# Four stacked graph layers on eight cores: adjacency and x loaded in two halves, with the engines' lists reordered

## The chip, the cores and the metric

The kernel runs on the 8 cores of one Trainium2 chip. Each core takes 8 of the 64 graphs and runs the same program on them; nothing is exchanged between the cores. The metric is device time in microseconds of the slowest core.

## The reference

For each of 64 graphs with 128 nodes and 256 features (x is 64 x 128 x 256, adj is 64 x 128 x 128, all fp32), four graph layers follow one another. After each of them the rows are normalised:

```python
# layer 0: hypergraph convolution twice, with relu and a layer norm between, plus x
H = (adj != 0); w = adj's first row
P = Dn[:, None] * (H @ (Be[:, None] * H.T))      # Dn = 1 / (H @ w), Be = 1 / column sums of H
h = relu(P @ (x @ W1.T) + b1)                    # 512 wide
y = P @ (layer_norm(h) @ W2.T) + b2 + x
# layer 1: graph attention: leaky relu scores, mask where adj <= 0.5, softmax, product, elu
# layer 2: GCN: tanh(norm(adj) @ (x @ W) + b)
# layer 3: attention over nodes: q, k, v of x, w = q . (adj @ k) / 16, softmax, weights times v
# before the next layer: subtract the row's mean, divide by its standard deviation
```

## The kernel before

A core's 8 graphs are four groups of two (GROUP = 2, NG = 4). Every step is a small function of a group: px:2 is the step px for group 2. The program is written by hand for the five engines. For each engine the order of its steps is one list in the source (PE_ORDER, DVE_ORDER, ACT_ORDER, POOL_ORDER), and an engine works its list strictly from front to back. Steps wait for one another by semaphores alone, so a step whose input is not there holds up everything behind it in the same list. SyncE issues all transfers from one queue.

The steps that matter here, group by group:

- VectorE: HT_of (adj != 0, counts, and Binv, lines 559 to 565), D_inv (Dinv and the degree, 568 to 577), PT_of (the matrix P, transposed, 583), mask_of (588), px_low and the other low parts (593), v0 to v3 (each with row statistics, 617 to 620), norm0 to norm3 (one of the two graphs of a group, 627), uz (708 to 713). Once for all: loops (needs diag), W1_low (553), W2_sum (524, 526), W2_center (531, 532) and smask_cols (543), which waits for nodemask.
- ScalarE: S_of (783), x2_of (2x, for the residual, 821), W1_high (746), gamma_W2 and beta_W2 (753, 759), px_high and the other high parts (788), r_of (829), r_high, r_sq, adjTm_of (815), ATd_of (807), e_exp (869), wh_scaled (877), tanh (890), the other half of norm0 to norm3 (908).
- GpSimd: HTB_of (971), AT_of, deg_rsqrt, xb_of (2x + b2, waits for b2 and nodemask, 999), beta_sum (942, 944), W2_low (948), r_low_back, sq_sum (1004, 1006), h_rstd, and scale0 to scale3 (1017 to 1022), which make the rstd of each norm.
- TensorE: Dn_cols (335), S_product (346), D_rows (354), px (363), h (290, 24 matmuls), y (389, 24 matmuls), ss (396), py (403), x1T and x3T (412), wh (290), wh1_rows (434), hp (443), nx (453), agg (290), z (472), u and v (290), wrow (498), pcols (503). Once for all: wa_product (312), W2_sums (303, 305), qk_product (323). warm (298) is a matmul on a constant tile whose result nobody reads.

Products in fp32r are made of a high and a low part of each operand, three matmuls for one. So h:0 needs px_high:0, px_low:0, W1_high and W1_low; and y:0 needs W2_high and W2_low, which start from W2_sums.

Before, adj (512 KB for a core) is one transfer with one semaphore and so is x (1 MB). The order of issue is adj, diag, b1, x, W1, gamma, beta, W2, b2, nodemask, and then the weights of the later layers.

Of the kernel before, what the change touches and what calls it, by code (L numbers as in the profile page):

```python
# [1093 lines left out]
```

## Time and profile before

| | us |
|---|---|
| median of 3 timed runs (117.74, 118.38, 124.7) | 118.38 |
| the profiled execution | 117.13 |
| its span on the slowest core, core 3 | 115.1 |
| spans of the other cores | 113.6 to 114.9 |

Shares of the span on core 3: TensorE busy 80%, VectorE 65%, ScalarE 60%, GpSimd 60%. The span runs from the first to the last instruction of a core; the 2.0 us between span and time lie around it. In what follows, times are microseconds from the start of the span. Numbers of lines are those of the kernel before.

### The profile page before, as it was taken

To read this page: it belongs to the slowest core of one execution; us is meant where nothing else is said; L and a number is where in the kernel's file an instruction comes from. 1 tells how busy PE (TensorE), PEld (TensorE's weight loads), DVE (VectorE), ACT (ScalarE), POOL (GpSimd) and SP (SyncE) were. 2 spreads that over 40 slices of the span, in tenths; PEclk is the share of its full clock that TensorE was granted. 3 is DMA by queue.
4 is the path that set the end of the run, shared out by engine and by line. 5 is a ranking of instruction groups with operands and counts; after the bars stand their busy time and mean duration, and the time that the engine had idled before them with its cause. 6 is when DMAs were issued, how large, how long until landed. Compare 5 with 4: busy or idle time off the path is not lost.

```text
span 115.1 us, 2074 instructions; the slowest of 8 cores (113.6 to 115.1 us)
## 1 busy us (share of the span) xinstructions
PE 92.4 (80%) x636; PEld 84.2 (73%) x636; DVE 74.8 (65%) x255; ACT 69.3 (60%) x167; POOL 69.5 (60%) x120
## 2 busy tenths in 40 slices
PE   5479959998999999989982957967699999998000
PEld 4168949797999999979952947747698998996000
DVE  1187565266016738849388459688999997999740
ACT  4000499969943969459688288985797535451240
POOL 2046203998968989886869934468787444322350
PEclk9999999999999999999999599999999999999975
DMA  1987869300000000000000000000000000002222
GB/s 57 173 278 245 203 153 335 118 0 0 0 0 0 9 0 3 0 0 6 0 0 0 0 0 0 3 0 0 0 6 0 0 3 0 6 0 83 101 93 91
DMA packets 5339, 5.65 MB, mean 49 GB/s; under 512 B 1104, under 2 KB 4432, under 8 KB 5200
## 3 DMA queue, kind: packets, MB, share of 16 engines
q1 hardware_dynamic: 5328, 5.52, 16.9%
q8 instruction: 5, 0.08, 0.3%
q14 instruction: 6, 0.05, 0.1%
HBM read 4.47 MB, written 1.05 MB: 48 GB/s over the span
## 4 chain that ended last, share of the span: by engine, by line
POOL 22%; PE 19%; issue 15%; DMA 10%; DVE 10%; POOLq 9%; ACT 5%; SPq 5%; DVEq 1%; ACTq 0%
DMA nmask<-in_nodemask_t 10%; PE ps L290 7%; POOLq L1005 4%; POOL rstd L1019 4%; POOL VY L1004 3%; PE ps L389 2%; DVE X L627 2%; POOL xb L999 2%; PE ps L443 2%; POOL r_lo L953 2%; DVE VY L695 2%; POOL VY L1006 2%; PE ps L453 2%; POOL hrstd L1012 2%; POOLq L1018 2%
## 5 line engine op out<-in xcount | busy, mean ns | idle before, releaser
L788 ACT ACTIVATE FT_hi<-ps 128x512 fp32r<-128x512 f32 x16 | 9.5, 593 | 7.6 <-PE ps L412 4.0
L908 ACT ACTIVATE X<-VY,nmr,rstd 128x256 f32<-128x256 f32 x16 | 9.6, 598 | 7.3 <-POOL nmr L1022 7.2
L617 DVE BATCH_NORM_STATS2 bn<-VY 128x6 f32<-128x256 f32 x32 | 12.0, 416 | 2.6 <-POOL VY L988 1.6
L593 DVE TENSOR_TENSOR FT_lo<-ps,FT_hi 128x512 fp32r<-128x512 f32 x16 | 10.8, 678 | 2.7 <-ACT FT_hi L788 2.6
L1019 POOL TENSOR_TENSOR rstd<-vare,neg_half 128x2 f32<-128x2 f32 x16 | 11.1, 696 | 2.3
L1017 POOL TENSOR_TENSOR vare<-mv,eps 128x2 f32<-128x2 f32 x16 | 3.6, 225 | 13.1 <-DVE mv L620 13.0
L290 PE MATMUL ps<-FT_hi,w_hi 128*128 128x256 f32 x32 | 9.3, 291 | 1.4 <-DVE w_lo L553 1.4
L389 PE MATMUL ps<-w_hi,r_hi 128*128 128x258 f32 x32 | 9.7, 302 | 0.0
L290 PE MATMUL ps<-wuv_hi,FT_hi 128*128 128x256 f32 x32 | 9.6, 301 | 0.0
L627 DVE TENSOR_SCALAR X<-VY,mv,rstd 128x256 f32<-128x256 f32 x16 | 8.0, 507 | 2.1 <-POOL rstd L1019 2.0
L999 POOL TENSOR_TENSOR xb<-xb,b_row 128x512 f32<-128x512 f32 x4 | 5.1, 1279 | 6.6 <-DMA nmask<-in_nodemask_t 6.6
L389 PE MATMUL ps<-w_lo,r_hi 128*128 128x258 f32 x32 | 9.0, 283 | 0.0
L389 PE MATMUL ps<-w_hi,r_lo 128*128 128x258 f32 x32 | 9.0, 283 | 0.0
L290 PE MATMUL ps<-wuv_hi,FT_lo 128*128 128x256 f32 x32 | 9.0, 281 | 0.0
L290 PE MATMUL ps<-FT_hi,w_lo 128*128 128x256 f32 x32 | 9.0, 281 | 0.0
L290 PE MATMUL ps<-wuv_lo,FT_hi 128*128 128x256 f32 x32 | 9.0, 281 | 0.0
L290 PE MATMUL ps<-FT_lo,w_hi 128*128 128x256 f32 x32 | 9.0, 280 | 0.0
L821 ACT ACTIVATE xb<-X 128x512 f32<-128x512 f32 x4 | 2.5, 624 | 9.3 <-DMA X<-in_x 9.3
L443 PE MATMUL ps<-VY,score 128*128 128x256 f32 x16 | 4.6, 414 | 3.7 <-ACT VY L877 3.7
L988 POOL TENSOR_TENSOR VY<-VY 128x512 f32<-128x512 f32 x4 | 5.2, 1295 | 3.7 <-ACT VY L886 2.1
L290 PEld LDWEIGHTS ps<-FT_hi,w_hi 128*128 128x128 f32 x32 | 6.0, 189 | 1.6 <-issue 1.6
L290 PE MATMUL ps<-wgat_hi,FT_hi 128*128 128x258 f32 x16 | 5.7, 357 | 1.4 <-DVE FT_lo L593 1.4
(148 smaller groups left out, 331.4 us busy)
## 6 DMA issues: line engine op xcount, KB each, us to landing
X<-in_x SPq DMA_DIRECT2D x1, 1024.0 KB, 8.8
raw_w<-in_w_t SPq DMA_DIRECT2D x2, 512.0 KB, 10.1
...
adjT<-in_adj_t SPq DMA_DIRECT2D x1, 512.0 KB, 4.5
raw_qk_t<-in_wqk_t SPq DMA_DIRECT2D x1, 512.0 KB, 7.1
...
raw_gat<-in_gat_w SPq DMA_DIRECT2D x1, 256.0 KB, 10.9
...
```

What stands on the lines that cost most here:

```text
L290: last = mm(dst, left(s, k), right(w, k), start=k == 0 and n == 0, stop=k == KD - 1 and n == len(PARTS) - 1)
L389: mm(ps[:, 2 * g + q, 0:D + 2], R[s][:, g, k, q, :], W2[w][:, k, :], start=k == 0 and n == 0, stop=k == KH - 1 and n == len(PARTS) - 1)
L443: last = mm(rows_of(g, 0)[:, q, :], score[:, g, q, :], Y[:, g, q, :], start=True, stop=True)
L593: T.tensor_tensor(FT[1][:, g, :, :, :], chunks_of(g, bank), FT[0][:, g, :, :, :].bitcast(fp32), ALU.subtract).then_inc(s_ftlo[layer], 1)
L617: T.bn_stats(bn6[:, layer, g, q, :], V[:, g, q, :])
L627: last = T.tensor_scalar(X[:, g, q, :], V[:, g, q, :], mv[:, layer, g, q, 0:1], rstd[:, layer, g, q:q + 1], ALU.subtract, ALU.mult)
L788: A(FT[0][:, g, :, :, :], chunks_of(g, bank), ACT.Copy).then_inc(s_fthi[layer], 1)
L908: A(X[:, g, G - 1, :], V[:, g, G - 1, :], ACT.Identity, scale=rstd[:, layer, g, G - 1:G], bias=nmr[:, layer, g, G - 1:G]).then_inc(s_xna[l ...
L988: P.tensor_tensor(V[:, g, :, :], V[:, g, :, :], Y[:, g, :, :], ALU.add).then_inc(s_v1, 1)
L999: P.tensor_tensor(xb[:, g, :, :], xb[:, g, :, :], b2_row[:].unsqueeze(1).to_broadcast([N, G, D]), ALU.add).then_inc(s_xb, 1)
L1005: pool.drain()
L1019: P.tensor_tensor(rstd[:, layer, g, :], vare[:, layer, g, :], neg_half[:], ALU.pow).then_inc(s_rstd[layer], 1)
```

## The change

The transfer of adj becomes two of four graphs (groups 0 and 1, then groups 2 and 3), each with its own semaphore, and so does x. The order of issue becomes first half of adj, diag, first half of x, b1, W1, second half of adj, second half of x, gamma, beta, W2 and the rest as before. The waits in HT_of, mask_of, adjTm_of, px and x2_of are for the half that holds their group. The four lists hold the same entries in another order; no step is added or dropped.

```diff
-        l_adj = sem("l_adj")
-        l_x = sem("l_x")
+        l_adj = [sem("l_adj_first"), sem("l_adj_rest")]
+        l_x = [sem("l_x_first"), sem("l_x_rest")]
...
-            sp.dma_start(flat_adj[:, :, 0:N], adj_t).then_inc(l_adj, 16)
+            half = NGRAPH // 2
+            sp.dma_start(flat_adj[:, 0:half, 0:N], adj_t[:, 0:half, :]).then_inc(l_adj[0], 16)
             sp.dma_start(diag[:].rearrange("p g q -> p (g q)"), diag_t).then_inc(l_diag, 16)
+            sp.dma_start(flat_x[:, 0:half, :], x[:, 0:half, :]).then_inc(l_x[0], 16)
             sp.dma_start(b1_sb[:], b1_cols).then_inc(l_b1, 16)
-            sp.dma_start(flat_x, x).then_inc(l_x, 16)
             sp.dma_start(raw_w1[:], rows(w1_t)).then_inc(l_w1, 16)
+            sp.dma_start(flat_adj[:, half:NGRAPH, 0:N], adj_t[:, half:NGRAPH, :]).then_inc(l_adj[1], 16)
+            sp.dma_start(flat_x[:, half:NGRAPH, :], x[:, half:NGRAPH, :]).then_inc(l_x[1], 16)
             sp.dma_start(gamma_sb[:], gamma_cols).then_inc(l_w2, 16)
...
-                pe.wait_ge(l_x, 16)
+                pe.wait_ge(l_x[g // 2], 16)
...
-                dve.wait_ge(l_adj, 16)
+                dve.wait_ge(l_adj[g // 2], 16)
...
-                act.wait_ge(l_x, 16)
+                act.wait_ge(l_x[g // 2], 16)
```

The lists, before and after:

```diff
 PE_ORDER
-    warm:0 warm:1 warm:2 Dn_cols:0 S_product:0 Dn_cols:1 warm:3 warm:4 S_product:1 D_rows:0 Dn_cols:2 D_rows:1 px:0
-    px:1 D_rows:2 S_product:2 h:0 warm:5 px:2 wa_product W2_sums Dn_cols:3 h:1 D_rows:3 qk_product y:0 ss:0 S_product:3
-    h:2 px:3 py:0 y:1 ss:1 h:3 py:1 x1T:0 y:2 ss:2 wh:0 x1T:1 wh1_rows:0 py:2 y:3 ss:3 wh:1 x1T:2 wh1_rows:1 py:3 hp:0
-    hp:1 wh:2 x1T:3 wh1_rows:2 wh:3 nx:0 wh1_rows:3 hp:2 agg:0 nx:1 hp:3 agg:1 nx:2 x3T:0 z:0 agg:2 u:0 nx:3 z:1 wrow:0
-    x3T:1 agg:3 u:1 v:0 pcols:0 wrow:1 x3T:2 v:1 z:2 pcols:1 x3T:3 u:2 z:3 u:3 wrow:2 v:2 wrow:3 pcols:2 v:3 pcols:3
+    warm:0 warm:1 warm:2 Dn_cols:0 S_product:0 D_rows:0 S_product:1 Dn_cols:1 px:0 warm:3 D_rows:1 Dn_cols:2
+    S_product:2 px:1 warm:4 D_rows:2 h:0 px:2 warm:5 W2_sums wa_product h:1 Dn_cols:3 qk_product y:0 S_product:3 ss:0
+    D_rows:3 h:2 px:3 py:0 y:1 ss:1 h:3 py:1 x1T:0 y:2 ss:2 wh:0 x1T:1 wh1_rows:0 y:3 ss:3 py:2 wh:1 wh1_rows:1 hp:0
+    py:3 x1T:2 hp:1 wh:2 x1T:3 wh1_rows:2 wh:3 wh1_rows:3 nx:0 hp:2 agg:0 nx:1 hp:3 agg:1 nx:2 x3T:0 agg:2 z:0 u:0 nx:3
+    x3T:1 wrow:0 z:1 agg:3 u:1 v:0 x3T:2 pcols:0 z:2 wrow:1 v:1 u:2 x3T:3 pcols:1 z:3 u:3 wrow:2 v:2 wrow:3 pcols:2 v:3
+    pcols:3
 DVE_ORDER
-    const mask_of:0 loops HT_of:0 HT_of:1 mask_of:1 HT_of:2 D_inv:0 HT_of:3 D_inv:1 PT_of:0 PT_of:1 mask_of:2 D_inv:2
-    px_low:0 W1_low W2_sum PT_of:2 px_low:1 wa_cols W2_center r_low_front:0 D_inv:3 px_low:2 PT_of:3 h_var:0 y_of:0
-    r_low_front:1 v0:0 px_low:3 h_var:1 norm0:0 y_of:1 r_low_front:2 v0:1 smask_cols r_low_front:3 x1_low:0 mask_of:3
...
-    norm2:1 uz:0 nx_low:3 v2_stat:2 x3_low:1 w_max:0 agg_b:3 p_row:0 norm2:2 uz:1 v2_stat:3 w_max:1 x3_low:2 norm2:3
-    p_row:1 v3:0 x3_low:3 uz:2 v3:1 w_max:2 uz:3 p_row:2 w_max:3 norm3:0 norm3:1 p_row:3 v3:2 v3:3 norm3:2 norm3:3
+    const HT_of:0 loops HT_of:1 D_inv:0 PT_of:0 D_inv:1 mask_of:0 HT_of:2 PT_of:1 D_inv:2 HT_of:3 W1_low PT_of:2
+    px_low:0 px_low:1 smask_cols W2_sum mask_of:1 r_low_front:0 W2_center px_low:2 wa_cols D_inv:3 r_low_front:1
+    PT_of:3 h_var:0 y_of:0 v0:0 mask_of:2 px_low:3 norm0:0 h_var:1 y_of:1 r_low_front:2 v0:1 mask_of:3 r_low_front:3
...
+    norm1:3 norm2:1 uz:0 nx_low:3 x3_low:1 v2_stat:2 w_max:0 agg_b:3 p_row:0 norm2:2 uz:1 v2_stat:3 x3_low:2 w_max:1
+    v3:0 norm2:3 p_row:1 uz:2 x3_low:3 v3:1 w_max:2 uz:3 p_row:2 w_max:3 norm3:0 norm3:1 p_row:3 v3:2 v3:3 norm3:2
+    norm3:3
 ACT_ORDER
-    x2_of:0 S_of:0 S_of:1 px_high:0 W1_high x2_of:1 gamma_W2 S_of:2 beta_W2 px_high:1 r_of:0 px_high:2 x2_of:2 r_high:0
-    r_sq:0 W2_high ATd_of:0 adjTm_of:0 GAT_high adjTm_of:1 r_of:1 r_high:1 uv_raw h_mean2:0 S_of:3 r_sq:1 adjTm_of:2
-    px_high:3 r_of:2 r_sq:2 h_mean2:1 r_high:2 norm0:0 ATd_of:1 r_of:3 r_high:3 x2_of:3 x1_high:0 h_mean2:2 norm0:1
-    wh_cols:0 score_of:0 r_sq:3 x1_high:1 e_exp:0 GCN_high wh_scaled:0 h_mean2:3 norm0:2 wh_cols:1 score_of:1 UV_high
-    e_exp:1 x1_high:2 h_neg:0 wh_scaled:1 h_exp:0 norm0:3 wh_cols:2 h_neg:1 x1_high:3 score_of:2 ATd_of:2 h_exp:1
-    norm1:0 e_exp:2 wh_scaled:2 wh_cols:3 nx_high:0 score_of:3 h_neg:2 norm1:1 h_exp:2 e_exp:3 tanh:0 nx_high:1
-    wh_scaled:3 h_neg:3 norm1:2 h_exp:3 norm2:0 nx_high:2 tanh:1 x3_high:0 z_of:0 ATd_of:3 adjTm_of:3 norm1:3 tanh:2
-    norm2:1 nx_high:3 x3_high:1 z_of:1 p_exp:0 tanh:3 norm2:2 x3_high:2 p_cols:0 p_exp:1 norm2:3 p_cols:1 x3_high:3
...
+    S_of:0 ATd_of:0 W1_high x2_of:0 S_of:1 S_of:2 px_high:0 x2_of:1 px_high:1 beta_W2 gamma_W2 r_of:0 r_high:0
+    px_high:2 ATd_of:1 W2_high x2_of:2 adjTm_of:0 r_sq:0 x2_of:3 r_of:1 uv_raw r_high:1 S_of:3 r_sq:1 h_mean2:0 r_of:2
+    px_high:3 r_high:2 adjTm_of:1 h_mean2:1 GAT_high norm0:0 ATd_of:2 r_sq:2 r_of:3 x1_high:0 r_high:3 r_sq:3 h_mean2:2
+    norm0:1 wh_cols:0 x1_high:1 score_of:0 h_mean2:3 e_exp:0 wh_scaled:0 wh_cols:1 score_of:1 GCN_high UV_high e_exp:1
+    norm0:2 wh_scaled:1 h_neg:0 x1_high:2 h_exp:0 h_neg:1 h_exp:1 norm0:3 wh_cols:2 x1_high:3 score_of:2 e_exp:2
+    wh_cols:3 norm1:0 wh_scaled:2 score_of:3 nx_high:0 h_neg:2 h_exp:2 e_exp:3 norm1:1 wh_scaled:3 tanh:0 nx_high:1
+    h_neg:3 norm1:2 h_exp:3 tanh:1 nx_high:2 norm2:0 x3_high:0 ATd_of:3 norm1:3 z_of:0 tanh:2 norm2:1 nx_high:3
+    x3_high:1 z_of:1 p_exp:0 adjTm_of:2 tanh:3 norm2:2 x3_high:2 p_cols:0 norm2:3 p_exp:1 z_of:2 adjTm_of:3 x3_high:3
...
 POOL_ORDER
-    identity HTB_of:0 HTB_of:1 AT_of:0 deg_rsqrt:0 HTB_of:2 deg_rsqrt:1 HTB_of:3 xb_of:0 AT_of:1 AT_of:2 beta_sum
-    xb_of:1 deg_rsqrt:2 r_low_back:0 W2_low sq_sum:0 xb_of:2 r_low_back:1 h_rstd:0 sq_sum:1 AT_of:3 deg_rsqrt:3 GAT_low
...
+    identity AT_of:0 HTB_of:0 HTB_of:1 deg_rsqrt:0 HTB_of:2 deg_rsqrt:1 AT_of:1 deg_rsqrt:2 HTB_of:3 beta_sum
+    r_low_back:0 xb_of:0 W2_low xb_of:1 sq_sum:0 r_low_back:1 AT_of:2 h_rstd:0 sq_sum:1 xb_of:2 r_low_back:2 scale0:0
...
```

## Rows read from the trace of the kernel before

**Rows 1.** Busy time of each engine in one stretch, core 3.

```profile
30.00:50.00 20.00, 20.00 (x165) 19.75 (x164) 10.39 (x27) 13.63 (x31) 17.15 (x26) 1.00 0.01 2
```

**Rows 2.** ScalarE in order of time, core 3: start, duration, line, what.

```profile
11.33 0.63 ACT L821 ACTIVATE xb<-X 128x512 f32<-128x512 f32 x1 [9.33 <-DMA X<-in_x]
11.87 0.79 ACT L783 ACTIVATE S<-ps 128x256 f32<-128x256 f32 x2
...
14.65 1.05 ACT L746 ACTIVATE w_hi<-raw_w 128x1024 fp32r<-128x1024 f32 x1
...
16.12 1.70 ACT L753 ACTIVATE raw_w2c<-raw_w,gamma_sb 128x256 f32<-128x256 f32 x4
```

**Rows 3.** GpSimd in order of time, core 3.

```profile
19.01 1.29 POOL L999 TENSOR_TENSOR xb<-xb,b_row 128x512 f32<-128x512 f32 x1 [6.64 <-DMA nmask<-in_nodemask_t]
...
26.66 2.41 POOL L948 TENSOR_TENSOR w_lo<-raw_w2c,w_hi 128x1032 fp32r<-128x1032 f32 x1 [0.38 <-ACT w_hi L835]
```

**Rows 4.** SyncE's queue in order of time, core 3.

```profile
0.72 0.63 SPq L254 DMA_DIRECT2D adjT<-in_adj_t  x1
...
2.55 0.43 SPq L257 DMA_DIRECT2D X<-in_x  x1
```

**Rows 5.** Transfers: number, size, us from issue to landing, core 3.

```profile
adjT<-in_adj_t SPq DMA_DIRECT2D x1, 512.0 KB, 4.5
...
diag<-in_diag_t SPq DMA_DIRECT2D x1, 4.0 KB, 4.0
```

**Rows 6.** VectorE in order of time, core 3.

```profile
6.61 0.17 DVE L565 RECIPROCAL Binv<-Bemax 128x2 f32<-128x2 f32 x1
...
7.67 0.17 DVE L565 RECIPROCAL Binv<-Bemax 128x2 f32<-128x2 f32 x1
...
15.73 1.23 DVE L553 TENSOR_TENSOR w_lo<-raw_w,w_hi 128x1024 fp32r<-128x1024 f32 x1 [0.25 <-ACT w_hi L746]
...
23.92 0.42 DVE L531 COPY beta_w<-ps 128x256 f32<-128x256 f32 x1 [1.45 <-PE ps L305]
```

**Rows 7.** TensorE in order of time, core 3.

```profile
17.10 0.35 PE L290 MATMUL ps<-FT_hi,w_hi 128*128 128x256 f32 x1 [1.42 <-DVE w_lo L553]
...
23.18 0.70 PE L305 MATMUL ps<-beta_sums,ones 128*128 128x256 f32 x2 [0.38 <-POOL beta_sums L944]
...
27.60 0.40 PE L354 MATMUL ps<-ident,Dinv 128*128 128x128 f32 x2 [0.45 <-DVE Dinv L577]
...
29.38 0.47 PE L389 MATMUL ps<-w_hi,r_hi 128*128 128x258 f32 x1
...
33.24 0.36 PE L290 MATMUL ps<-FT_hi,w_hi 128*128 128x256 f32 x1
```

**Rows 8.** The third ss on TensorE, first core 0, then core 5.

```profile
48.09 0.50 PE L396 MATMUL ps<-mean_row,VY 128*128 128x1 f32 x4
...
46.42 0.50 PE L396 MATMUL ps<-mean_row,VY 128*128 128x1 f32 x4
```

**Rows 9.** Span and mean granted clock of each core.

```profile
core 0: 113.6 us, clock 0.980
...
core 5: 114.1 us, clock 0.951
```

**Rows 10.** Stretches of core 5; the clock is the third number from the right.

```profile
60.00:65.00 5.00, 4.20 (x21) 4.13 (x22) 2.32 (x7) 2.43 (x6) 4.57 (x9) 0.70 0.00 0
```

**Rows 11.** Waits of core 0: us in total, times, longest.

```profile
PE ps L443 <- ACT VY L877: 3.7, 2, 2.1
```

**Rows 12.** VectorE in order of time, core 0, the tail.

```profile
95.64 0.86 DVE L730 SCALAR_TENSOR_TENSOR VY<-ps,pcol,X 128x256 f32<-128x256 f32 x2
...
97.57 0.66 DVE L593 TENSOR_TENSOR FT_lo<-ps,FT_hi 128x512 fp32r<-128x512 f32 x1
...
101.34 0.40 DVE L708 CUSTOM_DVE_ANT_0 VY<-ps,VY 128x256 f32<-128x256 f32 x1
```

**Rows 13.** TensorE in order of time, core 0, the tail.

```profile
100.33 0.27 PE L498 MATMUL ps<-ident,wcol 128*2 128x128 f32 x1
```

More of the change, by code:

```diff
@@ L16 @@
-    px_low:0 W1_low W2_sum PT_of:2 px_low:1 wa_cols W2_center r_low_front:0 D_inv:3 px_low:2 PT_of:3 h_var:0 y_of:0
-    r_low_front:1 v0:0 px_low:3 h_var:1 norm0:0 y_of:1 r_low_front:2 v0:1 smask_cols r_low_front:3 x1_low:0 mask_of:3
-    h_var:2 norm0:1 y_of:2 leaky:0 v0:2 e_rec:0 x1_low:1 norm0:2 h_var:3 y_of:3 leaky:1 v0:3 e_rec:1 x1_low:2 v1:0
-    norm0:3 v1_stat:0 v1:1 x1_low:3 leaky:2 norm1:0 e_rec:2 v1_stat:1 nx_low:0 leaky:3 v1:2 norm1:1 agg_b:0 e_rec:3
-    v1_stat:2 nx_low:1 v2_stat:0 norm1:2 v1:3 agg_b:1 norm2:0 nx_low:2 v1_stat:3 x3_low:0 v2_stat:1 agg_b:2 norm1:3
@@ new lines @@
+    x1_low:0 norm0:1 h_var:2 y_of:2 leaky:0 x1_low:1 h_var:3 e_rec:0 v0:2 y_of:3 leaky:1 norm0:2 e_rec:1 v0:3 v1:0
+    x1_low:2 norm0:3 v1:1 v1_stat:0 x1_low:3 leaky:2 norm1:0 e_rec:2 v1_stat:1 nx_low:0 leaky:3 v1:2 norm1:1 e_rec:3
+    agg_b:0 v1_stat:2 nx_low:1 v2_stat:0 norm1:2 v1:3 agg_b:1 norm2:0 nx_low:2 v1_stat:3 v2_stat:1 x3_low:0 agg_b:2
+    norm1:3 norm2:1 uz:0 nx_low:3 x3_low:1 v2_stat:2 w_max:0 agg_b:3 p_row:0 norm2:2 uz:1 v2_stat:3 x3_low:2 w_max:1
+    v3:0 norm2:3 p_row:1 uz:2 x3_low:3 v3:1 w_max:2 uz:3 p_row:2 w_max:3 norm3:0 norm3:1 p_row:3 v3:2 v3:3 norm3:2
@@ L29 @@
-    e_exp:1 x1_high:2 h_neg:0 wh_scaled:1 h_exp:0 norm0:3 wh_cols:2 h_neg:1 x1_high:3 score_of:2 ATd_of:2 h_exp:1
-    norm1:0 e_exp:2 wh_scaled:2 wh_cols:3 nx_high:0 score_of:3 h_neg:2 norm1:1 h_exp:2 e_exp:3 tanh:0 nx_high:1
-    wh_scaled:3 h_neg:3 norm1:2 h_exp:3 norm2:0 nx_high:2 tanh:1 x3_high:0 z_of:0 ATd_of:3 adjTm_of:3 norm1:3 tanh:2
-    norm2:1 nx_high:3 x3_high:1 z_of:1 p_exp:0 tanh:3 norm2:2 x3_high:2 p_cols:0 p_exp:1 norm2:3 p_cols:1 x3_high:3
-    z_of:2 norm3:0 z_of:3 p_exp:2 p_exp:3 p_cols:2 p_cols:3 norm3:1 norm3:2 norm3:3
+    S_of:0 ATd_of:0 W1_high x2_of:0 S_of:1 S_of:2 px_high:0 x2_of:1 px_high:1 beta_W2 gamma_W2 r_of:0 r_high:0
@@ L34 @@
+    h_neg:3 norm1:2 h_exp:3 tanh:1 nx_high:2 norm2:0 x3_high:0 ATd_of:3 norm1:3 z_of:0 tanh:2 norm2:1 nx_high:3
+    x3_high:1 z_of:1 p_exp:0 adjTm_of:2 tanh:3 norm2:2 x3_high:2 p_cols:0 norm2:3 p_exp:1 z_of:2 adjTm_of:3 x3_high:3
+    p_cols:1 z_of:3 p_exp:2 p_exp:3 p_cols:2 norm3:0 p_cols:3 norm3:1 norm3:2 norm3:3
 """
 POOL_ORDER = """
-    identity HTB_of:0 HTB_of:1 AT_of:0 deg_rsqrt:0 HTB_of:2 deg_rsqrt:1 HTB_of:3 xb_of:0 AT_of:1 AT_of:2 beta_sum
-    xb_of:1 deg_rsqrt:2 r_low_back:0 W2_low sq_sum:0 xb_of:2 r_low_back:1 h_rstd:0 sq_sum:1 AT_of:3 deg_rsqrt:3 GAT_low
@@ L38 @@
-    scale0:0 h_rstd:1 r_low_back:2 sq_sum:2 scale0:1 h_rstd:2 r_low_back:3 sq_sum:3 scale0:2 h_rstd:3 xb_of:3 UV_low
-    scale0:3 v1_sum:0 GCN_low scale1:0 v1_sum:1 scale1:1 v1_sum:2 v2_sum:0 scale1:2 scale2:0 v1_sum:3 v2_sum:1 scale1:3
-    scale2:1 v2_sum:2 scale2:2 v2_sum:3 scale2:3 scale3:0 scale3:1 scale3:2 scale3:3
+    identity AT_of:0 HTB_of:0 HTB_of:1 deg_rsqrt:0 HTB_of:2 deg_rsqrt:1 AT_of:1 deg_rsqrt:2 HTB_of:3 beta_sum
+    r_low_back:0 xb_of:0 W2_low xb_of:1 sq_sum:0 r_low_back:1 AT_of:2 h_rstd:0 sq_sum:1 xb_of:2 r_low_back:2 scale0:0
@@ L41 @@
+    h_rstd:1 GAT_low sq_sum:2 scale0:1 r_low_back:3 h_rstd:2 sq_sum:3 h_rstd:3 xb_of:3 scale0:2 UV_low scale0:3
+    v1_sum:0 v1_sum:1 scale1:0 deg_rsqrt:3 GCN_low scale1:1 v1_sum:2 AT_of:3 v2_sum:0 scale1:2 scale2:0 v1_sum:3
+    v2_sum:1 scale1:3 scale2:1 v2_sum:2 scale2:2 v2_sum:3 scale2:3 scale3:0 scale3:1 scale3:2 scale3:3
 """
@@ L585, in mask_of @@
             def mask_of(g):
-                dve.wait_ge(l_adj, 16)
+                dve.wait_ge(l_adj[g // 2], 16)
                 T.tensor_scalar(negb[:, g, :, :], adjT[:, g, :, 0:N], 0.5, NEG_INF, ALU.is_le, ALU.mult).then_inc(s_negb, 1)
@@ L810, in adjTm_of @@
             def adjTm_of(g):
-                act.wait_ge(l_adj, 16)
+                act.wait_ge(l_adj[g // 2], 16)
                 act.wait_ge(l_small, 16 * 2)
```

## Prediction

> **What bounds the kernel now.** I read the busy shares first, then a table of stretches, then the head of the trace engine by engine, and last the other cores. No engine is near full over the whole span (TensorE 80%, the rest 60 to 65%), so the limit changes with the stretch. From 30 to 50 us TensorE is busy in every microsecond [rows 1]: what lets that stretch start earlier moves it as a block. After it come values that one engine hands to the next, with holes on TensorE. Before 30 us the limit is what has landed and who stands behind it: ScalarE waited 9.33 us for x and GpSimd 6.64 us for nodemask [rows 2, 3].
>
> The head on core 3: adjacency is issued at 0.72 us and takes 4.5 us, so it lands at 5.2; x is issued at 2.55 and ScalarE starts on it at 11.33 [rows 2, 4, 5]. Because x2_of:0 is the first entry of ScalarE's list, S_of:0 runs only at 11.87 [rows 2]. From there PT_of:0, px:0, px_high:0, W1_high at 14.65 and W1_low at 15.73 follow one another [rows 2, 6], and h:0 starts at 17.10 after TensorE had waited 1.42 us for W1_low; y:0 starts at 29.38, h:2 at 33.24 [rows 7].
>
> **Does an earlier head reach the end?** The cores differ, and that answers half of it. On core 5 ss:2 runs at 46.42, on core 0 at 48.09: 1.67 us earlier, so the full stretch carries a lead [rows 8]. Yet core 5 ends at 114.1 and core 0 at 113.6 [rows 9]. The table of core 5 says where the lead went: from 60 to 65 us the granted clock was 0.70, so part of the time at 1.2 instead of 2.4 GHz [rows 10]. From ss:2 to the end it is 65.5 us on core 0 and 67.7 on core 5; on core 3, the slowest, whose ss:2 is at 48.3, it is 66.8, with a clock of 0.83 in the same five microseconds. The slowest core already carries such a loss, so none is counted as new.
>
> **The change, part by part.**
>
> *The transfers.* The same bytes go in six pieces instead of four: two more issues on SyncE's queue, 0.63 us for adjacency and 0.43 for x [rows 4], so some 1.05 us for all that stand behind them (gamma, beta, W2, b2, nodemask). The first half of adjacency takes at most the 4.5 us of the whole and hardly less than the 4.0 of diag, 4 KB [rows 5]: it lands at 4.7 to 5.2; I take 4.8. The first half of x, issued near 2.1, takes from 4.5 (512 KB of adjacency) to the whole's 8.8 us (11.33 less 2.55): 6.6 to 10.9; I take 7.5, as half the bytes are ahead of its mark. The second half of adjacency, issued near 3.5, ends at the same 1.5 MB as x did at 11.33. Bounds are 8.0 (3.5 plus 4.5) and 12.3 (3.5 plus 8.8); I take 11.0, near the mark of equal bytes. W1, now at 1.25 MB, comes before it, near 10.
>
> A row and a rule stand side by side here. 4 KB took 4.0 us and 512 KB took 4.5 [rows 5]: size hardly showed. The Trainium skill, "DMA: Bandwidth & Descriptors", sections "Anatomy of one DMA" and "Bandwidth", says that every DMA pays about 2.0 us of fixed cost and advises transfers of 1 MiB and up; it speaks against halving. By its formula (fitted on the GpSimd path; an estimate) half of adjacency takes 2.6 us and the whole 3.2, a gain of 0.6 us where I take 0.4.
>
> *The new head.* S_of:0 is now first on ScalarE, so S_of:0 and PT_of:0 come near 7.5 and 8.5 us, and px:0 follows. Then W1_high blocks ScalarE until W1 lands, with x2_of:0 and S_of:1 queued behind it and PT_of:1 waiting for them; VectorE blocks at HT_of:2. From the landing at 11.0 VectorE has no rest: HT_of:2 1.06 (Binv at 6.61 and again at 7.67 for the next group), PT_of:1 0.34, D_inv:2 0.7, HT_of:3 1.06, W1_low 1.23 [rows 6], PT_of:2 0.34, px_low:0 0.65, together 5.4 us: h:0 at 16.4. TensorE's side chain (HTB:2, S_product:2, px:1, a warm matmul, D_rows:2) is through near 15.1, when PT_of:2 wants it. By the latest landing h:0 is at 17.7.
>
> From h:0 to y:0 there were 12.28 us, of which TensorE waited 0.38 for beta_sums and 0.45 for Dinv:3 [rows 7], and 0.24 were D_rows:3, which moves behind y:0. Left are 11.2 us: y:0 at 27.6. From y:0 to h:2 it was 3.86 us [rows 7], now 4.1 with D_rows:3: h:2 at 31.7 instead of 33.24, **-1.5 us**.
>
> Two chains must be in time for that. W2_sum stands behind gamma_W2, about 1.6 us on ScalarE after beta_W2's same 1.6 [rows 2], done near 19.0. And it stands behind **smask_cols**, moved on VectorE from far later to just ahead of it, which waits for nodemask: 19.0 us in the row of GpSimd that waited for it [rows 3], up to 1.05 more with the two issues. Queued behind it are W2_sum, mask_of:1, r_low_front:0 and W2_center. With 1.2 us for itself W2_sum is done at 20.2 to 21.2; TensorE comes for it at 20.65 (h:0, px:2 and a warm matmul, 4.2, after 16.4). I charge 0.2, bounds 0 and 0.6. This also caps the gain: however early h:0 is, y:0 comes 7.0 us (11.2 less 4.2) after W2_sum, so not before 27.0, -2.1 us. From W2_center to the end of W2_low it was 5.15 us (23.92 to 29.07) [rows 3, 6]; after W2_sums at 22.05 that gives 27.2, hidden with 0.4 us to spare under h:1 and qk_product; without that cover it costs one for one. beta_sum, no longer behind xb_of:0's 6.64 us, is early. **Head: -1.3 us**, bounds -2.1 and 0.
>
> *The middle.* After ss:2, y:3 goes ahead of py:2 and hp:0 ahead of py:3. Core 0 has its two holes before hp:1 and hp:3, 3.7 us in sum, the longer 2.1 [rows 11]. Walking the new lists: GCN_high and UV_high (the latter of W1_high's size, 1.05 us [rows 2]) now stand ahead of e_exp:1, so hp:1 comes no earlier, and x1T:2, moved behind py:3, makes wh:2 some 0.8 later; wh_scaled:3, moved ahead of tanh:0, takes most of the shorter hole out again. Sum 0, bounds -1.4 and +0.8.
>
> *The tail.* v3:0 now stands ahead of norm2:3 on VectorE, 1.93 us (95.64 to 97.57) [rows 12]; u:2 (12 matmuls, some 1.5) ahead of x3T:3 on TensorE; adjTm_of:3 (two small activations, some 0.6) ahead of x3_high:3 on ScalarE. The first two run beside each other, and uz:2 comes earlier in return. uz:3 starts at 101.34, 1.0 us after wrow:2 shows that u:3 was done (100.33) [rows 12, 13], which absorbs a part. I charge +0.2, bounds 0 and +1.0.
>
> Sum: the profiled execution took 117.13 (span 115.1 and 2.0 around it); less 1.3, plus 0.2 is 116.0. Of the three timed runs the two lower ones stand 0.6 and 1.25 above the profiled one (the median, 118.38, is the latter); with 0.95 the forecast is 117.0.
>
> **The rivals.** *B, the holes close too.* If the new lists also take 1.6 us of the 3.7, without the +0.2, the sum is -2.9: 115.2. For it: TensorE idles there for values, not for want of work. Against it: my walk leaves the hole before hp:1 in place.
>
> *C, the head is no earlier.* Landing at 12.3 and nodemask late leave y:0 near 29 and the sum at 0: 118.1. For it: a small transfer takes nearly as long as a large one. The Trainium skill's advice to batch transfers points this way ("DMA: Bandwidth & Descriptors", "Bandwidth").
>
> *D, the last group is held up.* x3T:3 slips by the 1.93 of v3:0 and x3_high:3 by 0.6 more, and the slack of 1.0 is used up by others: +2.5 at the end against -1.3 at the head, 119.3. It decides once u:3 starts over 1.0 us later, counted from h:2. Against it: VectorE may reach v3:0 while norm2:3 still waits for its rstd. With C's head as well it is 120.6.
>
> **How the numbers follow.** Forecast 0.46, B 0.22, C 0.18, D 0.14. A measurement of this kernel tells about 2% from no change, 2.4 us: under 116.0 is faster, over 120.75 slower. B lies nearly all under 116.0 (0.20) and of the forecast's own range, 115.6 to 118.0, a small part (0.07): faster 0.27. Of D somewhat over half, with C's head or with a fallen clock on the slowest core (67.7 against 65.5 us, 2.2), goes over: slower 0.08. Same 0.65. The range 114.4 to 119.4 leaves out B's and D's far ends.
>
> **What would show it.** Right: S_of:0 near 7.5 us, the second half of adjacency near 11, h:0 near 16.4, at most 0.6 us of wait at W2_sums, h:2 near 31.7, ss:2 near 46.8 on the slowest core, then the same hole before hp:1. Wrong: h:0 after 17; W2_sum held past 20.5 by smask_cols; or ss:2 early but the time from it to the end outside 65 to 67 us.

## The result: slower by 1.7%, and where the time is in the profile after

The changed kernel takes **120.12 us** (median of 5 runs, 119.45 to 127.27) against 118.38 before (117.5 to 124.75, 5 runs); the ratio is 1.0173, with a 95% interval of 1.0116 to 1.0229. The forecast was 117.0 us and the range 114.4 to 119.4, so the prediction was wrong, in size and in sign. Ratios, and the means over cores in experiments 4 and 5, leave out executions in which some cores ran in a slower state, so a ratio and the medians of all runs need not agree.

Here are first the spans and the mean granted clocks of the cores, after. Of before, see [rows 9].

```profile
core 0: 118.1 us, clock 0.961
core 1: 113.0 us, clock 0.982
...
core 3: 117.3 us, clock 0.960
...
core 7: 115.5 us, clock 0.942
```

One core is faster than all of before (113.0; they had 113.6 to 115.1), the others stand 0.4 to 3.0 us above 115.1. So the change has something to give, and something takes it on most cores. I follow core 0, the slowest. SyncE's queue on it, start and duration of each issue, where [rows 4] had two issues for the same data:

```profile
0.73 0.43 SPq L257 DMA_DIRECT2D adjT<-in_adj_t  x1
1.21 0.50 SPq L258 DMA_DIRECT2D diag<-in_diag_t  x1
1.76 0.42 SPq L259 DMA_DIRECT2D X<-in_x  x1
...
3.18 0.47 SPq L262 DMA_DIRECT2D adjT<-in_adj_t  x1
3.69 2.54 SPq L263 DMA_DIRECT2D X<-in_x  x1
6.27 0.67 SPq L264 DMA_DIRECT2D gamma_sb<-in_gamma_cols  x1
```

The issues start as forecast (x 1.76, second half of adjacency 3.18), except that the second half of x occupies the queue for 2.54 us. Then VectorE, which answers to [rows 6]: start, duration, and in brackets the idle time before and what ended it.

```profile
4.21 0.29 DVE L564 TENSOR_SCALAR_CACHE_REDUCE HT<-adjT 128x128 f32<-128x128 f32 x1 [2.89 <-DMA adjT<-in_adj_t]
...
12.77 0.29 DVE L564 TENSOR_SCALAR_CACHE_REDUCE HT<-adjT 128x128 f32<-128x128 f32 x1 [2.41 <-DMA adjT<-in_adj_t]
...
13.95 0.42 DVE L588 TENSOR_TENSOR PT<-S,ps 128x256 f32<-128x256 f32 x1 [0.18 <-PE ps L359]
14.59 0.16 DVE L575 TENSOR_SCALAR Dsafe<-ps 128x2 f32<-128x2 f32 x1 [0.22 <-PE ps L340]
...
16.42 1.21 DVE L558 TENSOR_TENSOR w_lo<-raw_w,w_hi 128x1024 fp32r<-128x1024 f32 x1
18.76 0.42 DVE L588 TENSOR_TENSOR PT<-S,ps 128x256 f32<-128x256 f32 x1 [1.13 <-PE ps L359]
19.10 1.28 DVE L598 TENSOR_TENSOR FT_lo<-ps,FT_hi 128x512 fp32r<-128x512 f32 x2
20.30 0.76 DVE L548 TENSOR_SCALAR smask<-nmask 128x8 f32<-128x8 f32 x1
```

The first half of adjacency is there at 4.2, the second only at 12.77. W1_high had run at 11.93 (next fence), so W1_low could have started at 12.99; it starts at 16.42, because the list puts the second half's work (HT_of:2, PT_of:1, D_inv:2, HT_of:3) ahead of it. ScalarE, answering to [rows 2]:

```profile
7.25 0.38 ACT L788 ACTIVATE S<-ps 128x256 f32<-128x256 f32 x1 [5.24 <-PE ps L351]
...
11.93 1.06 ACT L751 ACTIVATE w_hi<-raw_w 128x1024 fp32r<-128x1024 f32 x1 [3.31 <-DMA raw_w<-in_w_t]
```

S_of:0 is at 7.25, as forecast (7.5); W1_high then waits for W1. And TensorE, answering to [rows 7]. 19.84 is h:0, 25.71 W2_sums, 32.30 y:0, 36.46 h:2.

```profile
10.58 2.05 PE L368 MATMUL ps<-PT,X 128*128 128x128 f32 x8 [1.18 <-DMA X<-in_x]
...
15.53 1.91 PE L368 MATMUL ps<-PT,X 128*128 128x128 f32 x8
...
18.09 0.64 PE L359 MATMUL ps<-ident,Dinv 128*128 128x128 f32 x2
19.84 0.58 PE L295 MATMUL ps<-FT_hi,w_hi 128*128 128x256 f32 x1 [1.11 <-DVE FT_lo L598]
20.21 0.41 PE L295 MATMUL ps<-FT_lo,w_hi 128*128 128x256 f32 x1
20.43 0.41 PE L295 MATMUL ps<-FT_hi,w_lo 128*128 128x256 f32 x1
...
23.56 0.28 PE L295 MATMUL ps<-FT_hi,w_lo 128*128 128x256 f32 x1
23.68 0.28 PE L295 MATMUL ps<-FT_hi,w_hi 128*128 128x256 f32 x1
...
24.39 1.05 PE L368 MATMUL ps<-PT,X 128*128 128x128 f32 x8
...
25.71 0.59 PE L308 MATMUL ps<-w_sums,mean_row 128*128 128x256 f32 x2
...
32.30 0.47 PE L394 MATMUL ps<-w_hi,r_hi 128*128 128x258 f32 x1
...
36.46 0.37 PE L295 MATMUL ps<-FT_hi,w_hi 128*128 128x256 f32 x1
```

Read the distance between starts, not the durations: up to 23.4 us the matmuls of h:0 start 0.214 us apart, from 23.56 on 0.12. The eight matmuls of px:0 take 2.05 us, the eight of px:2 (24.39) 1.05. On core 0 TensorE works at half its rate until 23.4 us, on core 3 until 22.6. From its first to its last start h:0 takes 4.43 us on core 0 and 4.35 on core 3, and 2.8 on the other six and on all eight cores of before. From y:0 on the rate is full and core 0 keeps its distance: ss:2 at 51.47, where before had 46.42 to 48.78.

TensorE begins at the half rate in the kernel before too, but leaves it sooner. On core 3 of before it has left it by the second of these rows: two matmuls of D_rows take 0.41 us there, and 0.64 in the row at 18.09 above.

```profile
11.19 1.04 PE L346 MATMUL ps<-HT,HTB 128*128 128x128 f32 x4
12.04 0.41 PE L354 MATMUL ps<-ident,Dinv 128*128 128x128 f32 x2
```

After, px:1 is still at the half rate (1.91 us and more) on cores 0, 2, 3, 4 and 5, and at the full rate (1.06) on cores 1, 6 and 7. The half rate is the lower of the clock's two levels, 1.2 and 2.4 GHz: over 10 to 15 us the granted clock reads 0.50 on core 2. On core 0 it reads 1.00 over the same stretch, with matmuls just as slow. First core 0, then core 2:

```profile
10.00:15.00 5.00, 4.42 (x18) 4.11 (x19) 1.93 (x12) 1.85 (x3) 1.15 (x2) 1.00 1.07 333
...
10.00:15.00 5.00, 4.23 (x17) 3.45 (x17) 1.59 (x10) 1.85 (x3) 0.95 (x2) 0.50 1.02 321
```

The third place where time is lost is late. The stretch from 80 to 90 us, first core 0, then core 1 (busy time of PE, PEld, DVE, ACT, POOL; the third number from the right is the granted clock):

```profile
80.00:90.00 10.00, 8.22 (x50) 7.71 (x51) 7.62 (x23) 5.51 (x12) 7.36 (x18) 0.83 0.01 2
...
80.00:90.00 10.00, 8.83 (x68) 8.28 (x69) 8.69 (x28) 6.52 (x15) 6.29 (x13) 1.00 0.00 0
```

Seven of eight cores have 0.83 there, that is, part of the time at 1.2 rather than 2.4 GHz; no core of before does, though one, core 5, falls to 0.66 from 75 to 80 us. From ss:0 to the end it is 80.7 us on core 1 and 82.2 to 83.3 on the seven; in before it was 81.1 to 81.9 on the cores whose clock held.

### The profile page after: what moved, and what is told of

The parts are those of the page before. It is cut to its first block, busy times and chain, and to the rows that moved or that the text cites. A ratio compares the mean times of both kernels' runs of the same rounds, so it can differ in the third digit from the quotient of the medians.

```text
span 118.1 us, 2076 instructions; the slowest of 8 cores (113.0 to 118.1 us)
## 1 busy us (share of the span) xinstructions
PE 97.3 (82%) x636; PEld 88.2 (75%) x636; DVE 73.9 (63%) x255; ACT 69.9 (59%) x167; POOL 71.1 (60%) x120
## 2 busy tenths in 40 slices
DMA packets 5499, 5.65 MB, mean 48 GB/s; under 512 B 1136, under 2 KB 4464, under 8 KB 5488
## 3 DMA queue, kind: packets, MB, share of 16 engines
HBM read 4.47 MB, written 1.05 MB: 47 GB/s over the span
## 4 chain that ended last, share of the span: by engine, by line
PE 52%; issue 11%; ACT 10%; DMA 7%; DVE 7%; POOL 6%; POOLq 2%; DVEq 1%; SPq 1%
PE ps L295 20%; PE ps L394 10%; DMA X<-in_x 7%; PE ps L368 5%; POOL rstd L1024 3%; PE ps L408 2%; DVE FT_lo L598 2%; POOL VY L998 2%; PE ps L417 2%; PE ps L303 2%; PE ps L458 2%; PE ps L328 2%; ACT FT_hi L793 1%; ACT VY L895 1%; ACT score L874 1%
## 5 line engine op out<-in xcount | busy, mean ns | idle before, releaser
L1024 POOL TENSOR_TENSOR rstd<-vare,neg_half 128x2 f32<-128x2 f32 x16 | 11.2, 700 | 2.3
L1022 POOL TENSOR_TENSOR vare<-mv,eps 128x2 f32<-128x2 f32 x16 | 3.9, 243 | 13.2 <-DVE mv L625 13.1
L295 PE MATMUL ps<-FT_hi,w_hi 128*128 128x256 f32 x32 | 10.2, 319 | 1.1 <-DVE FT_lo L598 1.1
L295 PE MATMUL ps<-FT_lo,w_hi 128*128 128x256 f32 x32 | 9.7, 302 | 0.0
L295 PE MATMUL ps<-FT_hi,w_lo 128*128 128x256 f32 x32 | 9.7, 302 | 0.0
L834 ACT ACTIVATE r<-ps,b_sb 128x256 f32<-128x256 f32 x16 | 6.4, 464 | 3.8 <-PE ps L295 3.8
L295 PEld LDWEIGHTS ps<-FT_hi,w_hi 128*128 128x128 f32 x32 | 6.8, 214 | 1.5 <-DVE FT_lo L598 1.5
L958 POOL TENSOR_TENSOR r_lo<-r,r_hi 128x512 fp32r<-128x512 f32 x4 | 5.1, 1283 | 4.7 <-ACT r_hi L845 4.6
L976 POOL TENSOR_TENSOR HTB<-HT,Binv 128x256 f32<-128x256 f32 x4 | 3.3, 837 | 7.1 <-DVE Binv L570 7.1
L417 PE MATMUL ps<-ident,X 128*128 128x128 f32 x32 | 5.1, 282 | 3.0 <-ACT X L913 3.0
L632 DVE TENSOR_SCALAR X<-VY,mv,rstd 128x256 f32<-128x256 f32 x16 | 6.3, 406 | 1.6 <-POOL rstd L1024 1.6
L368 PE MATMUL ps<-PT,X 128*128 128x128 f32 x32 | 6.1, 352 | 1.2 <-DMA X<-in_x 1.2
```

Source lines behind the costliest of these rows:

```text
L295: last = mm(dst, left(s, k), right(w, k), start=k == 0 and n == 0, stop=k == KD - 1 and n == len(PARTS) - 1)
L417: last = nc.tensor.transpose(chunks_of(g, 1)[:, k, q, :], X[:, g, q, feature_chunk(k)], ident[:])
L632: last = T.tensor_scalar(X[:, g, q, :], V[:, g, q, :], mv[:, layer, g, q, 0:1], rstd[:, layer, g, q:q + 1], ALU.subtract, ALU.mult)
L834: A(r[:, g, m, :, :].rearrange("p q n -> p (q n)"), ps[:, 2 * g + 1 - m // 2, m % 2 * G * N:(m % 2 + 1) * G * N], ACT.Relu, bias=b1_sb[:, ...
L958: P.tensor_tensor(R[1][:, g, back, :, :], r[:, g, back, :, :], R[0][:, g, back, :, :].bitcast(fp32), ALU.subtract).then_inc(s_rlo_back, 1)
L1024: P.tensor_tensor(rstd[:, layer, g, :], vare[:, layer, g, :], neg_half[:], ALU.pow).then_inc(s_rstd[layer], 1)
```

## The experiments

Ranges in these paragraphs are over the eight cores of the profiled execution. "Rate" is what the transfers moved between 5 and 9 us. Before: rate 206 to 257 GB/s, W1_high at 13.8 to 15.8, h:0 at 16.24 to 18.21. After: 130 to 161 GB/s, second half of adjacency used from 12.15 to 13.14, W1_high at 11.3 to 12.35, h:0 at 17.84 to 19.84. Each ratio is against the kernel before, run again beside the experiment on the same chip: its median was 117.65 us for experiments 1 to 4 and 117.81 for 5 to 8.

**1. The six transfers alone, with the four lists of before.**

```
-    px:0 warm:3 D_rows:1 Dn_cols:2 ...      (the lists of the change)
+    Dn_cols:2 D_rows:1 px:0 ...             (the lists of before)
```

> The six transfers and half waits of the changed kernel, with the four lists of the kernel before. If the late landings are the loss (in the changed kernel the second half of adjacency starts VectorE at 12.2 to 13.1 us), D_inv:0 stands behind HT_of:2 in this list and the whole head waits: px:0 not before 14 us, h:0 near 19 and the span 1 to 2 us above the kernel before, 119 to 120.5. If the transfers cost nothing and the lists are the loss: 117.5 to 118.4.

Measured: 121.43 us (4 runs), ratio 1.0355 [1.0225, 1.0485]. The rate is 109 to 160 GB/s: the loss of rate comes with the transfers. h:0 comes at 21.0 to 22.7. The old order has Dn_cols:2 ahead of px:0 on TensorE, and Dn_cols:2 needs the second half of adjacency (12.0 to 13.1), while W1_high stands behind px_high:0. On core 6, ScalarE:

```profile
18.65 0.60 ACT L793 ACTIVATE FT_hi<-ps 128x512 fp32r<-128x512 f32 x1 [7.49 <-PE ps L368]
19.14 1.05 ACT L751 ACTIVATE w_hi<-raw_w 128x1024 fp32r<-128x1024 f32 x1
```

**2. The lists alone, with the transfers of before.**

```
-    sp.dma_start(flat_x[:, 0:half, :], x[:, 0:half, :]) ...   and three more halves
+    sp.dma_start(flat_x, x) ...                               and adjacency whole
```

> The four lists of the changed kernel, with adjacency and x in one transfer each and issued as before. If the landings are the loss: all of adjacency is there at 5.2 us, HT_of:2 runs near 8, W1_high waits only for W1 near 12.5, h:0 comes at 16 to 17.5 and the kernel is level with or faster than before, 116.5 to 118.4. If the lists are the loss (v3:0 ahead of norm2:3, smask_cols, a cold TensorE): 119 to 120.5 as with the halves.

Measured: 119.23 us (6 runs), ratio 1.0147 [1.0075, 1.0218]. The rate is whole (191 to 285 GB/s), W1_high starts at 12.0 to 13.6, some 2 us earlier than before, and yet h:0 comes at 18.5 to 20.3, later than before, and y:0 at 29.3 to 31.1 (before 27.6 to 29.9). The lists cost time by themselves. The two halves of the change don't add up: with the new transfers the new lists are better than the old ones (1.0173 against 1.0355), with the old transfers worse. VectorE on core 4 shows how:

```profile
14.12 0.42 DVE L583 TENSOR_TENSOR PT<-S,ps 128x256 f32<-128x256 f32 x1 [0.84 <-PE ps L354]
...
16.30 1.21 DVE L553 TENSOR_TENSOR w_lo<-raw_w,w_hi 128x1024 fp32r<-128x1024 f32 x1
17.43 0.41 DVE L583 TENSOR_TENSOR PT<-S,ps 128x256 f32<-128x256 f32 x1
17.76 1.28 DVE L593 TENSOR_TENSOR FT_lo<-ps,FT_hi 128x512 fp32r<-128x512 f32 x2
```

W1_high was through at 13.02, and W1_low follows only at 16.30, behind PT_of:1 (which waits for D_rows:1, now behind px:0), D_inv:2 and HT_of:3; px_low:0 comes last, behind PT_of:2. Before, px_low:0 stood ahead of W1_low, and h:0 followed W1_low directly [rows 7].

**3. The change, with three more warm groups on TensorE:** two ahead of px:0, one ahead of h:0. They write nothing that is used. The kernel before had warm:3 and warm:4 ahead of px:0; the change had moved both behind it.

```
-    Dn_cols:1 px:0 warm:3 D_rows:1 Dn_cols:2 S_product:2 px:1 warm:4 D_rows:2 h:0
+    Dn_cols:1 warm:6 warm:7 px:0 warm:3 D_rows:1 Dn_cols:2 S_product:2 px:1 warm:4 D_rows:2 warm:8 h:0
```

> The changed kernel with three more matmuls on the constant tile, two ahead of px:0 and one ahead of h:0, where TensorE stood idle 1.2 and 1.1 us. If the half rate of TensorE in the head is the cause of the spread among the cores (y:0 from 28.65 to 32.3 us): all cores start y:0 before 30 and the kernel gains 1 to 2 us, 118 to 119. If only the landings count: 120, no change.

Measured: 118.25 us (117.7 to 119.46, 4 runs), ratio 1.0144 [1.002, 1.0267]. As a time it can't be told from the change; the profile is plain. TensorE on core 0, to be laid beside that of the change:

```profile
10.78 1.92 PE L368 MATMUL ps<-PT,X 128*128 128x128 f32 x8
...
15.12 1.06 PE L368 MATMUL ps<-PT,X 128*128 128x128 f32 x8
...
18.43 0.38 PE L295 MATMUL ps<-FT_hi,w_hi 128*128 128x256 f32 x1 [1.17 <-DVE FT_lo L598]
18.65 0.28 PE L295 MATMUL ps<-FT_lo,w_hi 128*128 128x256 f32 x1
...
29.26 0.47 PE L394 MATMUL ps<-w_hi,r_hi 128*128 128x258 f32 x1
```

px:1 takes 1.06 us instead of 1.91, and h:0 runs at full rate, on all eight cores (2.8 us). y:0 comes at 28.55 to 29.57 instead of 28.65 to 32.3, although the rate of the transfers is as low as in the change (115 to 173 GB/s). Six cores need 65.1 to 65.7 us from ss:2 to the end, one 66.3, and the clock falls late on the eighth only (67.4). So the half rate in the head is a consequence of what TensorE does there, and it goes with a y:0 that is 2.7 us later on the slowest core (32.30 against 29.57).

**4. The change, with each half of x and of adjacency in one piece in HBM.** In the change a half of x is, for every partition, 4 KB of a row of 8 KB; here the input is laid out as two arrays, and each transfer reads its 512 KB (of adjacency 256 KB) without gaps. The number of packets is 5,499 in both, so their size is not what differs.

```
-            sp.dma_start(flat_x[:, 0:half, :], x[:, 0:half, :]).then_inc(l_x[0], 16)
+            sp.dma_start(flat_x[:, 0:half, :], x).then_inc(l_x[0], 16)
-            sp.dma_start(flat_x[:, half:NGRAPH, :], x[:, half:NGRAPH, :]).then_inc(l_x[1], 16)
+            sp.dma_start(flat_x[:, half:NGRAPH, :], x_rest).then_inc(l_x[1], 16)
...
```

> The changed kernel, each half of x and of adjacency lying in one piece in HBM instead of every other 4 KB and 2 KB. From 4 to 9 us the changed kernel moved 20 to 173 GB/s on core 0, the kernel before 200 to 330. If the strided source is the cause: over 200 GB/s there, the second half of adjacency lands near 11, and the kernel gains about 1.5 us, 118.5. If the cause is the mix of transfers in flight: landings and time as in the changed kernel, 120.

Measured: 117.84 us (116.09 to 118.91, 10 runs), ratio 1.0077 [1.0019, 1.0135]. 5 to 9 us on core 0: the change, this version, and before. The last number is GB/s, the one ahead of it the busy share of the DMA engines.

```profile
5.00:9.00 4.00, 3.76 (x17) 3.40 (x18) 2.03 (x13) 1.08 (x3) 2.21 (x4) 1.00 0.81 137
```

```profile
5.00:9.00 4.00, 3.46 (x14) 3.12 (x15) 2.44 (x18) 0.93 (x3) 2.27 (x4) 1.00 0.75 206
```

```profile
5.00:9.00 4.00, 1.90 (x8) 1.82 (x9) 2.72 (x19) 0.00 (x0) 1.21 (x3) 1.00 0.81 231
```

The engines are as busy in the change as before and move 0.6 of the bytes. In one piece the rate is back (194 to 285 GB/s), the second issue of x takes 0.60 to 0.62 us instead of 1.62 to 3.96 (2.54 on core 0), the second half of adjacency is used from 10.4 to 12.1, W1_high runs at 9.1 to 11.2, px:0 waits for no landing, and h:0 is at 16.15 to 17.5. The ratio falls by about 1% (1.0173 to 1.0077), with intervals that just overlap.

With the landings cured the head does what was forecast: ss:2 comes at 46.19 to 47.53, and the profiled execution takes 116.09, where the working gave 116.0. But it was the fastest of the ten. Over the executions behind the ratio a core's span is 113.8 us on average (before 114.3), so the cores are ahead of before, and yet the slowest core of each execution is not (115.2 in both): its mean granted clock is 0.916 to 0.944 in this version and 0.950 to 0.981 in before. What is left of the loss here goes with the clock of the slowest core; that the clock alone makes it is not shown.

**5. Both: in one piece, and three more warm groups** (the edits of 3 and 4).

```
+    warm:6 warm:7 px:0 ... warm:8 h:0      and x, x_rest, adj_t, adj_rest
```

> Contiguous halves and the three more matmuls on the constant tile together. If the strided halves and TensorE's half rate in the head are two separate losses (0.96% and 0.3% or more of the changed kernel's 1.7%): their gains add up and the kernel is level with or faster than the one before, ratio 0.995 to 1.005. If they are the same loss seen twice, it stays at the 1.008 of contiguous halves alone.

Measured: 117.5 us (116.97 to 126.03, 10 runs), ratio 0.9983 [0.994, 1.0025]: with both edits the changed kernel is level with before, between 0.6% below and 0.3% above. The gains add up as numbers, but not for the expected reason. h:0 is at 17.15 to 18.4, 1 us later than in 4, because with the landing early px:0 waits behind the two warm groups instead; and in 4 the rate of px:1 and h:0 was full on all eight cores already, so there was no half rate left there to cure. What did move is the clock over the whole run: 0.966 on average over the cores here, 0.959 in 4, 0.967 in before on this chip. Why the warm groups in the head should do that is open.

**6. Only x in one piece; adjacency in halves with gaps, as in the change.**

```
-            sp.dma_start(flat_adj[:, half:NGRAPH, 0:N], adj_rest).then_inc(l_adj[1], 16)
+            sp.dma_start(flat_adj[:, half:NGRAPH, 0:N], adj_t[:, half:NGRAPH, :]).then_inc(l_adj[1], 16)
```

> The changed kernel with the halves of x in one piece each in HBM and adjacency strided as in the change. If x is what the strided source slows (it is in flight from 4 to 9 us, when 130 GB/s moved on core 0 and 1): over 200 GB/s there and the ratio near the 1.008 of both contiguous. If it is adjacency: no difference from the changed kernel, 1.017.

Measured: ratio 0.9897 [0.9825, 0.9969], median of all ten runs 118.19 us (115.85 to 118.84). The ratio rests on two of the ten executions, 117.27 and 115.85, and the median of all is above that of before on the same chip (117.81), so I don't call it a gain. What it does tell is the place: rate 186 to 300 GB/s, second half of adjacency from 10.5 to 11.9, W1_high at 9.2 to 11.1, all as in 4. The gaps that cost are those of x (4 KB taken, 4 KB left), not those of adjacency (2 KB and 2 KB, half as many bytes). TensorE on core 0:

```profile
9.72 2.05 PE L368 MATMUL ps<-PT,X 128*128 128x128 f32 x8
...
13.88 1.06 PE L368 MATMUL ps<-PT,X 128*128 128x128 f32 x8
...
17.55 0.39 PE L295 MATMUL ps<-FT_hi,w_hi 128*128 128x256 f32 x1 [1.96 <-DVE FT_lo L598]
17.78 0.28 PE L295 MATMUL ps<-FT_lo,w_hi 128*128 128x256 f32 x1
```

With x there in time TensorE is at its full rate by 13.9 without a warm group more; it then waits 1.96 us for px_low:0. The two faults are coupled: px:1 is at the half rate on five of eight cores of the change and on none in 4 and 6, where the lists are the same and x is early. How the waiting keeps the rate down is not shown. Busy time doesn't tell it: from 10 to 15 us TensorE was busy 4.82 us on core 3 of the change, whose px:1 took 1.91 us, and 4.46 on core 1, whose px:1 took 1.06.

**7. The change up to ss:2, then the order of before.** Each list is that of the change up to and with ss:2, r_low_front:3, r_high:3 and scale0:1, and holds the rest in the order of before.

```
-    ... y:2 ss:2 wh:0 x1T:1 wh1_rows:0 y:3 ss:3 py:2 wh:1 wh1_rows:1 hp:0 py:3 x1T:2 hp:1
+    ... y:2 ss:2 wh:0 x1T:1 wh1_rows:0 py:2 y:3 ss:3 wh:1 x1T:2 wh1_rows:1 py:3 hp:0 hp:1
```

> The changed kernel's transfers and the heads of its lists, and from ss:2 on the order of the kernel before. In the changed kernel seven of eight cores had a granted clock of 0.83 from 80 to 90 us, in the kernel before none, and from ss:2 to the end it took 66.5 to 67.7 us where that happened, 65.0 on the one core without. If the rewritten tail is a part of the loss: the clock stays at 1.00 there on most cores, 65.3 to 66.8 us from ss:2, and the ratio falls to about 1.005 to 1.010. If the loss is the head alone: 1.017.

Measured: 121.79 us (4 runs), ratio 1.0261 [1.0146, 1.0376]: not better than the change. The clock did stay at 1.00 from 80 to 90 us, on all eight cores, as expected of a tail at fault; but it fell from 60 to 75 us on seven (to 0.66 at the lowest), and no time was gained. From ss:2 to ss:3 it is 7.8 us (change 5.47, before 6.94) and from ss:2 to the end 66.9 to 69.3 (change 65.0 to 67.7, before 65.3 to 67.7). In this stretch the mixture is worse than either order, so it doesn't price the new tail against the old one.

**8. The second half of adjacency right behind diag** (with the edits of 5).

```
+            sp.dma_start(flat_adj[:, half:NGRAPH, 0:N], adj_rest).then_inc(l_adj[1], 16)   (was behind W1)
             sp.dma_start(flat_x[:, 0:half, :], x).then_inc(l_x[0], 16)
```

> Contiguous halves, three more warm matmuls, and the second half of adjacency issued right behind diag instead of behind W1. If HT_of:2 waiting for that half (10.4 to 12.1 us with contiguous halves) sets h:0: HT_of:2 runs near 8 and h:0 one to two us earlier, near 15.5, with y:0 then held by W2_sum. If x or W1, both later now, set it: h:0 is no earlier and the time is that of contiguous halves with warm matmuls.

Measured: 118.41 us (10 runs), ratio 1.0058 [1.0015, 1.01]. HT_of:2 no longer waits for a landing, and h:0 is no earlier (17.3 to 18.8). VectorE on core 0:

```profile
9.37 0.28 DVE L564 TENSOR_SCALAR_CACHE_REDUCE HT<-adjT 128x128 f32<-128x128 f32 x1
...
14.12 0.42 DVE L588 TENSOR_TENSOR PT<-S,ps 128x256 f32<-128x256 f32 x1 [3.75 <-ACT S L788]
...
16.30 1.20 DVE L558 TENSOR_TENSOR w_lo<-raw_w,w_hi 128x1024 fp32r<-128x1024 f32 x1
```

The wait has moved. PT_of:1 needs S_of:1, which stands behind W1_high on ScalarE, and W1 is now one transfer later. Two chains of nearly equal length lead to VectorE's stretch ahead of W1_low; earlier adjacency shortens only one.

## Why the prediction was wrong, by its steps

- **The landings: the step that failed first.** The first half of adjacency (forecast 4.8) was there by 3.9 to 4.5, where the whole had come by 4.8 to 6.1: 1.1 us sooner on average, and I had taken 0.4. For the others I had counted bytes and took the rate of before as given. With x in two halves with gaps it fell from 206 to 257 down to 130 to 161 GB/s: the first half of x came by 9.3 to 11.1 where px:0 waited for it (forecast 7.5), the second half of adjacency at 12.15 to 13.14 (11.0, bound 12.3), W1 at 11.3 to 12.35 (near 10). Experiments 1, 4 and 6 show the cause, x with gaps. The Trainium skill ("DMA: Bandwidth & Descriptors", "Bandwidth") advises transfers of 1 MiB and up, which speaks against any halving. Experiment 4 keeps the six transfers, their sizes and their number, and has the rate back (194 to 285 GB/s): it was not the halving but the source with gaps.
- **VectorE from the landing to h:0: 7.07 us on core 0 (19.84 less 12.77), forecast 5.4.** The list of operations was right. The difference is waits: 0.18 and 0.22 for TensorE, 0.16 of issue, and 1.13 us of PT_of:2 for D_rows:2, which I had through "near 15.1" and which ran at 18.09, behind px:1 and a warm group at half rate. Together 1.69. The work of the second half ahead of W1_low was priced in the 5.4; experiment 2 shows that this order makes h:0 late even at the whole rate.
- **TensorE at full rate from h:0 to y:0: 12.46 us on core 0, forecast 11.2.** On core 1 it was 10.81 (17.98 to 28.79), so the sum itself was good; half rate adds 1.62 (4.43 less 2.81). Not thought of: TensorE's rate in the head was put at full without a reason, and no rival had it otherwise, although the new list moves warm:3 and warm:4 behind px:0. Experiment 3 shows that the rate depends on what TensorE does there.
- **The sum.** On core 0 h:0 is 3.44 late (1.77 landing, 1.67 VectorE), y:0 4.70 (another 1.26), h:2 4.76 (36.46 against 31.7). The profiled execution took 120.12 where the working gave 116.0, 4.1 more: on core 0 the head accounts for all of it, and 0.7 came back behind it.
- **Clock losses, of which "none is counted as new".** Wrong as put: the fall of [rows 10], on three cores of before between 60 and 70 us, was on two of after, and a new one stood at 80 to 90 us on seven of eight. From ss:0 to the end that is the difference between 80.7 (core 1) and 82.2 to 83.3. Core 0's 66.6 us from ss:2 on is nevertheless inside the 65 to 67 that I had named; on cores 2, 6 and 7 it is 67.2 to 67.7.
- **W2_sum behind smask_cols: charged 0.2, worth 0.** W2_sums on TensorE (25.71) waited for nothing; smask_cols ran at 20.30. With h:0 late, nodemask was no longer a question. The cap named there, y:0 not before 27.0, is 27.2 by its own terms (20.2 and 7.0); nothing hung on it.
- **The middle and the tail.** On core 1, with the clock held, 80.7 us from ss:0 to the end is 0.4 to 1.2 less than on the cores of before whose clock held. y:3 ahead of py:2 brings ss:3 5.47 us after ss:2 instead of 6.94. The two holes before hp:1 and hp:3, which I had left in place, are gone on core 1 (3.7 us before, at most 0.3 now), as rival B had it in part; others came in their stead, 3.0 us ahead of x1T for X from ScalarE, so little of it reached the end. Rival D, the last group held up, needed u:3 over 1.0 us later counted from h:2. On core 1 it is 65.88 us (98.86 less 32.98) and before, on core 0, 65.70 (98.74 less 33.04), 0.2 later; on core 0 of the change it is 67.41, 1.7 later, but with the fall of the clock in it. D is not seen where the clock held; experiment 7 doesn't decide it.
- **Rival C** came nearest in kind (landing at 12.3, y:0 near 29, 118.1; D's 119.3 was nearer as a number, with nothing of its mechanism), but for another reason and still 2.0 us short: it had the late landing without its effect on TensorE's rate.

What sets the fall at 80 to 90 us stays open. It came with the new order behind ss:2 alone: on 7 of 8 cores in the change, on 4, 1, 5, 3, 5 and 2 in experiments 2, 3, 4, 5, 6 and 8, and on none in before and in experiments 1 and 7, which have the old order there. But it was on one core in experiment 3 and on five in experiment 4, with the same lists from h:1 on, so the lists alone don't set it, and nothing here isolates what does. Where it comes, a core of the change needs 66.5 to 67.7 us from ss:2 to the end instead of 65.0. Whether a single transfer with gaps in pieces of 8 KB would be slow too was not tried, nor px_low:0 put ahead of W1_low and the second half's work, which experiment 2 points to as the next thing to change. Of the 1.7% the gaps in x are shown as a cause, worth about 1% (1.0173 against 1.0077), and the lists as another (1.0147 with the old transfers); as the two don't add up, no share is given to either. The half rate is shown as a mechanism in the head, while its share of the time has an interval as wide as itself.
